# Decoder layer on eight cores: score groups paired four row strips abreast, with values, folds and node scores moved to other places of TensorE's queue

### What is the reference?

```python
# x: [4, 256, 256] f32, ctx_512: [4, 256, 64] f32
qkv = x @ w_qkv.T + b_qkv                    # 16 heads of 16
q, k = rope(q), rope(k)
attn = softmax(causal(q @ k.T * 16 ** -0.5)) # per head, 256 x 256
x = layernorm(x + (attn @ v) @ w_out.T + b_out)

def gat_layer(f, adj, W, a_self, a_neigh, b):   # 8 heads of 32, adj = x of above
    feat = f @ W
    e = leaky_relu(feat @ a_self [rows] + feat @ a_neigh [columns], 0.2)
    e = e + -1e10 * (1 - adj)
    return elu(softmax(e) @ feat + b)
x = layernorm(x + gat_layer(gat_layer(ctx_512, x, ...0), x, ...1))
# gate: softmax over 16 experts, top 4; experts of width 176, one shared of width 704
x = layernorm(x + experts(x) + sigmoid(x @ sg.T) * shared(x))
```

### Which lines change?

Groups of turned scores now run in pairs over all four strips, and the steps that stood between them find other places:

- `scores(5)` and `turned_scores(1)` become `scores_beside_turned(5, 1)`. `turned_scores(2)` and `(3)` become `two_turned_scores(2)`, `(4)` and `(5)` become `two_turned_scores(4)`, with the strips interleaved unit by unit.
- The banks are dealt anew: four pairs, (0, 1), (2, 3), (4, 5), (6, 7).
- The first fold moves from ahead of the values to after the second turn of q's tile 0. Node scores of layer 0 move to after the last turned scores, into bank 3, and DVE instead of ACT reads them from PSUM (one copy fewer).
- The values of both tiles go to bank 2, tile 1 after the turns of tile 1, and get their bias in one matmul of 512 columns in place of two of 256; ACT copies both in one instruction of 512 columns in place of two of 256.
- SP issues the value weights and the mask ahead of the fold weights and ctx.
- `turn_attended(0)` comes after `weigh_values(1, 1)`, not before it.

```diff
-        first_bank = (0, 4, 5, 0)
-        turn_bank = (6, 2)
-        maxima_bank = (4, 0, 2, 4, 2, 4)
-        numerators_bank = (0, 0, 2, 4, 0, 2)
-        weighed_at = ((7, 7, 7, 7), (6, 6, 6, 3))
-        sums_bank, attended_bank = (7, 2), (1, 3)
+        first_bank = (6, 5, 0, 6)
+        turn_bank, values_bank, nodes0_bank = (6, 7), 2, 3
+        maxima_bank = (4, 0, 6, 4, 6, 4)
+        numerators_bank = (0, 2, 0, 6, 4, 0)
+        again_bank = (0, 0, 3)
+        weighed_at = ((2, 2, 2, 2), (7, 7, 7, 1))
+        sums_bank, attended_bank = (2, 3), (4, 1)
...
@@ SP
+            sp.dma_start(wqkv_sb[:, :, QK:3 * D], wqkv[:, :, QK:3 * D]).then_inc(S["wv_loaded"], 16)
+            sp.dma_start(cm[:], cmask).then_inc(S["mask_loaded"], 16)
             sp.dma_start(gw[:, :, G_W1R:G_END], gatw[:, :, G_W1R:G_END]).then_inc(S["fold_w_loaded"], 16)
             sp.dma_start(cw[:], ctxw).then_inc(S["ctx_loaded"], 16)
-            sp.dma_start(cm[:], cmask).then_inc(S["mask_loaded"], 16)
-            sp.dma_start(wqkv_sb[:, :, QK:3 * D], wqkv[:, :, QK:3 * D]).then_inc(S["wv_loaded"], 16)
...
@@ ACT
-            act.wait_ge(S["fold_ps"], 1)
-            act.activation(fold0[:].rearrange("p (s c) -> p s c", s=2)[:, :, 0:GH],
-                           PS[0:CF, 3, 0:GH].unsqueeze(1).broadcast_to([CF, 2, GH]), ACT.Copy).then_inc(S["fold_ready"], 1)
-            act.activation(folds0[:], PS[0:CF, 3, GH:2 * GH], ACT.Copy).then_inc(S["fold_ready"], 1)
-            turned_tile(0)
-            turned_tile(1)
-            values(0)
-            turned_tile(2)
-            turned_tile(3)
-            act.wait_ge(S["nodes0_ps"], 1)
-            act.activation(nodes0[:], PS[0:64, 7, D:D + T], ACT.Copy)
-            act.activation(nshi[:], PS[0:64, 7, D:D + T], ACT.Copy)
-            act.activation(self0[:], PS[:, 7, 0:NT * GH].rearrange("p (t h) -> p t h", h=GH),
-                           ACT.Copy).then_inc(S["nodes0_copied"], 1)
+            for n in range(4):
+                turned_tile(n)
             act.wait_ge(S["bias_rows_loaded"], 32)
             act.wait_ge(S["proj_ps"], NT)
             act.activation(row2[0:1, 0:QK], rows_sb[:, 0:QK], ACT.Copy).then_inc(S["bias_hi"], 1)
             act.wait_ge(S["turned_ps"], 5)
...
+            act.wait_ge(S["v_ps"], 1)
+            act.activation(vaug[:, :, :, 0:DH], PS[:, values_bank, :].rearrange("p (t h d) -> p t h d", t=NT, d=DH),
+                           ACT.Copy).then_inc(S["v_ready"], 1)
+            act.wait_ge(S["fold_ps"], 1)
+            act.activation(fold0[:].rearrange("p (s c) -> p s c", s=2)[:, :, 0:GH],
+                           PS[0:CF, nodes0_bank, 0:GH].unsqueeze(1).broadcast_to([CF, 2, GH]), ACT.Copy).then_inc(S["fold_ready"], 1)
+            act.activation(folds0[:], PS[0:CF, nodes0_bank, GH:2 * GH], ACT.Copy).then_inc(S["fold_ready"], 1)
             numerators(0)
-            values(1)
             act.wait_ge(S["turned_ps"], 6)
...
@@ PE
-            pe.wait_ge(S["fold_w_loaded"], 16)
-            for k in range(KD):
-                mm = pe.matmul(PS[0:CF, 3, 0:2 * GH], gw[:, k, G_W0R:G_W0R + CF], gw[:, k, G_A0:G_A0 + 2 * GH],
-                          start=(k == 0), stop=(k == KD - 1), skip_group_check=True)
-            mm.then_inc(S["fold_ps"], 1)
+            def first_folds():
+                pe.wait_ge(S["fold_w_loaded"], 16)
+                for k in range(KD):
+                    mm = pe.matmul(PS[0:CF, nodes0_bank, 0:2 * GH], gw[:, k, G_W0R:G_W0R + CF], gw[:, k, G_A0:G_A0 + 2 * GH],
+                              start=(k == 0), stop=(k == KD - 1), skip_group_check=True)
+                mm.then_inc(S["fold_ps"], 1)
...
+            def two_turned_scores(i):
+                for u in units_of(i):
+                    for n in (i, i + 1):
+                        for g in row_groups(n):
+                            mm = turned_score(n, u, g)
+                        if u == units_of(i)[-1]:
+                            mm.then_inc(S["st_ready"], 1)
...
             turn(1, 1, turn_bank[1], range(4))
-            pe.wait_ge(S["fold_ready"], 2)
-            pe.wait_ge(S["v_ready"], 1)
-            pe.wait_ge(S["ctx_loaded"], 16)
-            pe.matmul(PS[0:64, 7, D:D + T], fold0[:], cw[:, 0:T], start=True, stop=True, skip_group_check=True)
-            for t in range(NT):
-                mm = pe.matmul(PS[:, 7, t * GH:(t + 1) * GH], cw[:, t * P:(t + 1) * P], folds0[:], start=True,
-                               stop=True, skip_group_check=True)
-            mm.then_inc(S["nodes0_ps"], 1)
-            mask_scores(1, (3,))
+            project_values(1)
             pe.wait_ge(S["smax_done"], 1)
             mask_scores(1, (4, 5))
             pe.wait_ge(S["turned_act"], 4)
-            mask_scores(1, (2,))
+            mask_scores(1, (6, 7))
             two_scores(2)
 
             pe.wait_ge(S["smax_done"], 2)
-            turn(0, 0, 6, range(4))
-            pe.wait_ge(S["nodes0_copied"], 1)
-            project_values(1)
+            turn(0, 0, again_bank[0], range(4))
+            pe.matmul(PS[:, values_bank, :].rearrange("p (t c) -> p t c", t=NT), ones2[:],
+                      row2[:, QK:3 * D].unsqueeze(1).broadcast_to([64, NT, D]), start=False, stop=True,
+                      skip_group_check=True).then_inc(S["v_ps"], 1)
+            first_folds()
             pe.wait_ge(S["smax_done"], 3)
-            mask_scores(1, (2, 3))
+            mask_scores(1, (6, 7))
             pe.wait_ge(S["turned_act"], 5)
             scores_beside_turned(4, 0)
             pe.wait_ge(S["smax_done"], 4)
             mask_scores(1, (4, 5))
-            scores(5)
-            turn(1, 0, 6, range(2))
+            pe.wait_ge(S["v_ready"], 1)
+            pe.wait_ge(S["fold_ready"], 2)
+            scores_beside_turned(5, 1)
             pe.wait_ge(S["exp_done"], 1)
-            turned_scores(1)
+            turn(1, 0, again_bank[1], range(2))
             pe.wait_ge(S["smax_done"], 5)
             pe.wait_ge(S["turned_act"], 6)
-            turned_scores(2)
-            pe.wait_ge(S["v_ready"], 2)
+            two_turned_scores(2)
+            pe.wait_ge(S["smax_done"], 6)
+            pe.wait_ge(S["exp_done"], 2)
+            turn(1, 0, again_bank[2], range(2, 4))
             pe.wait_ge(S["masked"], 1)
             weigh_values(0, 1)
             weigh_values(0, 3)
-            pe.wait_ge(S["smax_done"], 6)
-            turn(1, 0, 6, range(2, 4))
-            turned_scores(3)
-            pe.wait_ge(S["turned_dve"], 1)
-            pe.wait_ge(S["exp_done"], 2)
-            turned_scores(4)
             pe.wait_ge(S["masked"], 2)
             weigh_values(0, 0)
             weigh_values(0, 2)
+            pe.wait_ge(S["turned_dve"], 1)
             pe.wait_ge(S["exp_done"], 3)
-            turned_scores(5)
+            two_turned_scores(4)
+
+            pe.wait_ge(S["ctx_loaded"], 16)
+            pe.matmul(PS[0:64, nodes0_bank, 0:T], fold0[:], cw[:, 0:T], start=True, stop=True, skip_group_check=True)
+            for t in range(NT):
+                mm = pe.matmul(PS[:, nodes0_bank, T + t * GH:T + (t + 1) * GH], cw[:, t * P:(t + 1) * P], folds0[:], start=True,
+                               stop=True, skip_group_check=True)
+            mm.then_inc(S["nodes0_ps"], 1)
             pe.wait_ge(S["sums_copied"], 1)
             turn_sums(0, range(4)).then_inc(S["sums_ps"], 1)
+            pe.wait_ge(S["exp_done"], 4)
             pe.wait_ge(S["masked"], 3)
             weigh_values(1, 0)
-            pe.wait_ge(S["exp_done"], 5)
             pe.wait_ge(S["ns_ready"], 1)
             pe.wait_ge(S["onehot_ready"], 1)
             spread(0, first_bank[0], 0)
-            turn_attended(0)
             pe.wait_ge(S["masked"], 4)
             weigh_values(1, 1)
+            pe.wait_ge(S["exp_done"], 5)
+            turn_attended(0)
             pe.wait_ge(S["wo_loaded"], 16 * 4)
             project(0)
             spread(1, first_bank[1], 0)
...
@@ DVE
-            dve.wait_ge(S["nodes0_copied"], 1)
-            dve.scalar_tensor_tensor(nsT[:, 0, :], nshi[:].bitcast(f32), low, nodes0[:], ALU.mult, ALU.add).then_inc(S["ns_ready"], 1)
...
-            copy_sums(0, 0, 4)
             dve.wait_ge(S["bias_hi"], 1)
             dve.tensor_tensor(row2[32:33, 0:QK], rows_sb[:, 0:QK], row2[0:1, 0:QK].bitcast(f32), ALU.subtract).then_inc(S["bias_lo"], 1)
+            copy_sums(0, 0, 4)
+            dve.wait_ge(S["nodes0_ps"], 1)
+            split = steps.mark(dve.tensor_copy(nshi[:], PS[0:64, nodes0_bank, 0:T]))
+            dve.tensor_copy(self0[:], PS[:, nodes0_bank, T:T + NT * GH].rearrange("p (t h) -> p t h", h=GH))
+            steps.wait(split)
+            dve.scalar_tensor_tensor(nsT[:, 0, :], nshi[:].bitcast(f32), low, PS[0:64, nodes0_bank, 0:T], ALU.mult,
+                                     ALU.add).then_inc(S["ns_ready"], 1)
             divide_attended(0)
```

(37 more changed lines are left out.)

8 lines of the change are left out of this document (1 added, 7 removed).

### Where does the old version spend its time?

One profiled execution on the slowest core, in us unless ns is written; L12 is line 12 of the kernel. 1 busy time (PEld: TensorE's weight loads), 2 busy tenths in 40 slices (PEclk: granted clock), 3 DMA queues, 4 the chain that ended last, 5 costly groups with the idle time before them and its releaser, 6 DMA issues.

```text
span 112.4 us, 2139 instructions; the slowest of 8 cores (111.1 to 112.4 us)
## 1 busy us (share of the span) xinstructions
PE 104.8 (93%) x812; PEld 75.9 (68%) x812; DVE 71.6 (64%) x194; ACT 62.8 (56%) x153; POOL 11.3 (10%) x26
## 2 busy tenths in 40 slices
PE   6979999999999999799899899999999999999950
PEld 2323577668776668466675475666999999999830
DVE  2031938664473798999668776399996697752222
ACT  3123045446666999996659951289765367016210
POOL 7000000003980102000000001020000000000000
PEclk9999999999999999999999999999999999999998
DMA  2998916999999999994000000000000000000001
GB/s 34 186 252 217 250 6 215 255 271 303 303 298 329 298 363 367 340 357 194 6 0 0 0 0 6 0 0 0 0 0 0 3 6 0 0 0 0 0 0 47
DMA packets 4143, 13.79 MB, mean 123 GB/s; under 512 B 869, under 2 KB 2405, under 8 KB 4006
## 3 DMA queue, kind: packets, MB, share of 16 engines
q1 hardware_dynamic: 3846, 13.14, 38.3%
q10 hardware_dynamic: 288, 0.52, 2.4%
HBM read 13.53 MB, written 0.13 MB: 122 GB/s over the span
## 4 chain that ended last, share of the span: by engine, by line
PE 66%; DVE 13%; ACT 10%; DMA 5%; issue 2%; POOL 0%; DVEq 0%; ACTq 0%
PE PS L961 13%; PE PS L977 11%; DMA wqkv_sb<-in_wqkv 5%; ACT work L390 5%; PE PS L640 5%; PE PS L631 3%; PE PS L555 3%; PE PS L594 3%; PE PS L709 3%; PE PS L970 3%; ACT work L381 3%; PE PS L681 2%; PE PS L699 2%; PE PS L623 2%; PE PS L575 2%
## 5 line engine op out<-in xcount | busy, mean ns | idle before, releaser
L961 PE MATMUL PS<-w,spare 128*128 128x352 f32 x96 | 18.3, 338 | 0.2 <-DVE w L1048 0.2
L961 PEld LDWEIGHTS PS<-w,spare 128*128 128x128 f32 x96 | 15.7, 188 | 0.9 <-issue 0.4
L546 PE MATMUL PS<-const-bfloat16-1.0 128*128 128x512 bf16 x45 | 14.3, 444 | 0.8 <-PEq L1386 0.8
L977 PE MATMUL PS<-probs,work 128*128 128x256 f32 (+1 forms) x56 | 13.3, 381 | 0.0
L390 ACT ACTIVATE work<-work,gmin 128x256 f32<-128x256 f32 x24 | 12.0, 515 | 0.2
L977 PEld LDWEIGHTS PS<-probs,work 128*128 128x128 f32 (+1 forms) x56 | 10.2, 190 | 1.4 <-issue 0.3
L1278 DVE SCALAR_TENSOR_TENSOR slots<-gy,comb,PS 128x176 f32<-128x176 f32 x20 | 7.0, 392 | 5.9 <-PE PS L961 5.9
L381 ACT ACTIVATE work<-PS,self 128x256 f32<-128x256 f32 x24 | 9.2, 492 | 2.6 <-PE PS L614 2.6
L1030 DVE TENSOR_REDUCE slots<-PS 128x4 f32<-128x1024 f32 (+1 forms) x6 | 7.2, 1223 | 4.4 <-PE PS L631 4.4
L1091 DVE CUSTOM_DVE_ANT_0 work<-work,mk 128x256 f32<-128x256 f32 x24 | 9.0, 420 | 1.4 <-ACT work L381 1.4
L546 PEld LDWEIGHTS PS<-const-bfloat16-1.0 128*128 128x128 bf16 x45 | 4.9, 114 | 6.4 <-issue 4.6
(11 more groups left out here) (192 smaller groups left out, 171.1 us busy)
## 6 DMA issues: line engine op xcount, KB each, us to landing
probs<-in_wdown SPq DMA_DIRECT2D x1, 3584.0 KB, 16.4
wg_sb<-in_wgate SPq DMA_DIRECT2D x2, 1760.0 KB, 17.2
wu_sb<-in_wup SPq DMA_DIRECT2D x2, 1760.0 KB, 21.7
wqkv_sb<-in_wqkv ACTq DMA_DIRECT2D x2, 256.0 KB, 6.5
gw<-in_gatw SPq DMA_DIRECT2D x1, 371.0 KB, 7.7
xT_sb<-in_xT SPq DMA_DIRECT2D x2, 128.0 KB, 6.4
wqkv_sb<-in_wqkv SPq DMA_DIRECT2D x1, 256.0 KB, 7.5
wo_sb<-in_wo SPq DMA_DIRECT2D x4, 64.0 KB, 4.9
```

What stands on the lines that cost most here:

```text
L546: pe.matmul(PS[:, bank, 0:cols], warm[:, 0:P], warm[:, 0:cols], start=True, stop=True, skip_group_check=True)
L961: mm = pe.matmul(PS[:, bank + c % 2, 0:CH], a, b, start=(n == 0), stop=(n == len(terms) - 1))
L977: mm = pe.matmul(PS[:, 4, 0:D], hidT[0:n, i, :], wd_sb[0:n, i, :], start=False, stop=(i == NHT - 1), skip_group_check=True)
```

### How long did it take before?

| quantity | value |
|---|---|
| runs | 113.83 and 115.41 us, median 114.62 |
| profiled execution, time of the run | 114.14 us |
| its span on the slowest core (core 3) | 112.4 us |
| spans of the eight cores | 111.1 to 112.4 us |
| PE busy | 104.8 us, 93% |
| DVE, ACT, POOL busy | 71.6, 62.8, 11.3 us |
| granted TensorE clock, mean of the cores | 0.991 to 1.000 |

### What happened to the run time?

The edit saved 1.9% of the run time.

The changed kernel takes 111.90 us (median of 11 runs, 111.36 to 112.27) against 113.94 us before (median of 10). The ratio is 0.981, with a 95% interval of 0.978 to 0.984: about 1.9% faster, clear of no change, and on the edge of the 2% that the prediction took as its line. The prediction said 112.6 us, within 111.3 to 114.5. Its gain was 1.7 us; measured are 2.0.

The account below looks back on a forecast made before the run. PE was taken to bound the stretch up to `project(0)`: 2.82 us out, less 0.58 and 0.59 idle, is 1.65; `project(0)` 1.68 us earlier gives 112.46 to 112.94, stated as 112.6 us, range 111.3 to 114.5.

Parts of the forecast that it names:

- The bound: From the q and k projections to `project(0)`: PE limits, busy 22.58 of 22.61 us; time taken out comes off one for one.
- the holes: Two new PE waits ahead of `project(0)`, behind copies of q3T and oT: 0.58 and 0.59 us standing still.
- the block: Everything after `project(0)`: same instructions and order, so it moves as one with `project(0)`, 1.68 us earlier.
- The taken-out work: PE ahead of `project(0)`: scores 3.48 in place of 6.11 us, value bias 0.19 less; 2.82 us out in all.
- Strict order: Rival, in the pairs: PE starts matmuls strictly in list order, a pair takes 2.8 us, total 115.7 us; chance 0.05.
- the first hole: Ahead of `two_turned_scores(2)`: PE waits for q3T's turn and ACT's copy, standing still 0.58 us.
- The hand-over to DVE: Ahead of `spread(0)`: `ns_ready` at 31.0 us, PE asks at 31.1; rival of lateness loses 0.3 to 1 us, chance 0.14.
- The loads: SP's list: value weights issued fifth come sooner though wanted 0.34 us earlier; cost nothing, at most 0.34 us.
- What the moves do early on: Up to the paired scores: first turn 0.65 us earlier, `scores_beside_turned(4, 0)` at 21.4 in place of 22.7 us.
- the second hole: Directly before `project(0)`: PE waits for DVE's copy behind `turn_attended(0)`, standing still 0.59 us.

Follow-up runs that it names:

- the experiment: The changed kernel with the two groups of each `two_turned_scores` issued one after the other; stretch 21.78 to 21.80 us, slowest core 111.10 us on the mean against 110.01.

### Why was the prediction right, point by point?

The bound, the holes and the block were as predicted; the lengths of some unchanged groups were not, and two misses there partly cancelled. These are PE's rows of the kernel before (core 3) at which the stretch is cut:

```profile
15.74 1.17 PE L631 MATMUL PS<-work 32*128 32x128 f32 x32
16.84 1.10 PE L594 MATMUL PS<-con,slots 128*128 128x128 f32 x8
17.87 0.64 PE L744 MATMUL PS<-cw,fold 64*64 64x256 f32 x2
...
19.52 1.15 PE L631 MATMUL PS<-work 32*128 32x256 f32 x16
...
22.69 0.48 PE L631 MATMUL PS<-work 32*128 32x256 f32 x2
...
32.12 0.65 PE L687 MATMUL PS<-con,slots 128*128 128x128 f32 x4
```

The five pieces between the starts of PE's groups, before (core 3), as predicted, and after (core 5):

| piece of the stretch | before | predicted | after |
|---|---|---|---|
| behind the projections to the first score | 3.60 | 2.95 | 2.82 |
| first score to `two_scores(2)` | 3.78 | 3.63 | 3.43 |
| to `scores_beside_turned(4, 0)` | 3.17 | 2.7 | 2.78 |
| to the end of the turned scores | 9.43 | 7.4 | 7.35 |
| from there to `project(0)` | 2.63 | 4.2 | 4.32 |
| sum | 22.61 | 20.9 | 20.70 |

- *The taken-out work.* The pairs took 1.22 us each (1.19 said). Strict order was excluded by the trace of before, and rightly. That strips would run side by side in any order was not in those rows, and it is not so: with runs of eight instructions per strip the pair takes 2.72 us. That the changed kernel keeps its runs to four is what made 1.19 good. Of the fourth piece, 1.08 us belong to the two pairs by the experiment, 1.0 to `scores_beside_turned(5, 1)` (1.10 for 1.06 + about 1.04), some 0.5 to neighbouring groups that no longer want the same strips (twice 1.76 with the groups apart, for 1.04 + 1.78 + 1.19), and 0.57 went into the first hole. Only the first of these was measured by a run of its own; the others are read from the rows.
- *The two holes.* 0.58 and 0.59 said, 0.57 and 0.61 found, with the releasers named. The granted clock stayed at 1.00 through both.
- *The hand-over to DVE.* `ns_ready` was to come 0.1 us ahead of PE; it came 0.13 ahead (29.79 to 29.92). The combination took the 0.47 us said. The prediction's reason, that POOL's adds are over by then, is not shown apart: one of its inputs now also comes from PSUM (`PS`) and not from `nodes`. The bias rows instruction ran beside POOL's residual adds and took 1.03 us in place of 0.68, and the adds 1.87 in place of the 1.59 of the earlier trace rows, without effect on PE.
- *The loads.* Costed at nothing, and no core of the changed kernel's profiled execution waits for the value weights. The new order is worth 0 to 0.35 us in the changed kernel, and no gain is seen in the one before.
- *The step that was mis-sized* is "What the moves do early on", the lengths of unchanged groups. A group of full height was 0.1 us shorter when the next group was of full height (128 rows) than when it was of 64 rows, as biases and node scores are. The turns of q's tile 1 took 0.93 us (15.19 to 16.12) where they had taken 1.03 before the node scores (16.84 to 17.87); the first value tile took 0.97 us in place of 1.06, and `project_values(1)`, put at "about 1.0 us", took 0.87 (16.12 to 16.99). Together this is most of the 0.33 us that the first two pieces came out short. The prediction carried lengths of before over to other neighbours. It goes the other way too: the second turns of tile 0, now followed by the bias, took 0.59 us and not 0.49, which is the 0.1 us by which the third piece is too long. Another 0.1 came back at the end, where PE took 0.15 us to start after DVE's copy and not 0.06. So the forecast of the stretch, off by 0.23 us, is a little better than its parts. The Trainium skill ("TensorEngine Tiling (Array Packing)", "Tiling Modes") says that a change of tiling mode drains the engine; these rows agree, at about 0.1 us for each change from 128 to 64 rows.
- *The ceiling.* "Even as good as it can be (pairs at 1.10) it gains 1.9 us" was too low for the same reason: with pairs at 1.22 us the stretch already gained 1.91, with pairs at 1.10 us 2.06, and with the second hole closed as well 2.45.
- *The size.* 1.68 us of gain in the stretch was said, 1.91 found, and 2.04 in the medians. The time, 111.90, is 0.7 us below the forecast and just at the low end of the 111.9 to 113.2 given as the forecast's own: 0.2 of it is the stretch, about 0.1 lies outside it, and the rest is the kernel before, for which two runs gave 114.62 and ten gave 113.94. The stated range, 111.3 to 114.5, was wide enough to hold this.

### What carries over to other kernels?

When PE is busy throughout a stretch, count the gain from the sum of its groups, but then walk every hand-over once: the 2.8 us taken out here became 1.9 at `project(0)`, and the two holes were to be had from rows of the trace before. A hole made by swapping two steps can be closed by swapping them back, if the banks allow it; ask for each swap which wait the moved step used to cover. Matmuls that use a part of the array's rows are best issued so that strips alternate after few instructions: after two a pair took 1.10 us here, after four 1.22, after eight 2.72.

### What was not expected of the hardware?

- A strip let the next one start ahead of three of its own waiting matmuls, and not of more (strips 0.555 us apart in a run of eight of 0.11 us each).
- With PE's records busy, the granted clock fell from 1.00 to 0.50 around the end of 2.7 us in which mostly one or two strips of 32 rows worked, on all eight cores with two such pairs and on two to five of eight with one. It cost 4.2 us on core 0 in the latter case (2.1 in the stretch, 2.1 behind it) and up to 9.6 in the former. That the few busy strips cause it is likely and not shown.
- A change from full height to 64 rows cost PE about 0.1 us, and `project(0)` started 0.15 us after DVE's copy of oT when PE had been idle for 0.6 us, 0.06 us after it when `spread(1)` had filled the hole.
